# Routing of layer 1 moved into the small attention, rows sent part by part

**Trace summary.** One profiled execution on the slowest core, in us unless ns is written; L12 is line 12 of the kernel. 1 busy time (PEld: TensorE's weight loads), 2 busy tenths in 40 slices (PEclk: granted clock), 3 DMA queues, 4 the chain that ended last, 5 costly groups with the idle time before them and its releaser, 6 DMA issues. The chain is left out here.

```text
span 2579.6 us, 57350 instructions
## 1 busy us (share of the span) xinstructions
PE 2112.8 (82%) x17532; PEld 1585.9 (61%) x17532; DVE 1788.3 (69%) x5920; ACT 1329.0 (52%) x3879; POOL 1105.1 (43%) x1372
## 2 busy tenths in 40 slices
PE   3889621899999996449999999999999998999900
PEld 3479621455555553437777777777777776999900
DVE  6567473777777774677777777777777775666636
ACT  1123221466666665526666666666666664655522
POOL 1746433122222211226666666533333332566625
PEclk9899855799999998779999999999999999999955
DMA  6258553444555551210000000000000001788682
GB/s 138 70 165 241 174 158 44 46 57 53 57 55 55 55 54 46 66 32 22 22 21 21 21 21 21 15 5 4 5 4 5 4 1 38 226 242 242 206 248 83
DMA packets 176188, 196.45 MB, mean 76 GB/s; under 512 B 18096, under 2 KB 140080, under 8 KB 175664
## 3 DMA queue, kind: packets, MB, share of 16 engines
q1 hardware_dynamic: 162736, 167.48, 29.8%
q0 software_dynamic: 13312, 27.49, 3.1%
HBM read 120.46 MB, written 50.63 MB: 66 GB/s over the span
## 5 line engine op out<-in xcount | busy, mean ns | idle before, releaser
L1705 POOL TENSOR_TENSOR a_prob<-a_prob,a_rec 128x256 f32<-128x256 f32 (+1 forms) x512 | 411.3, 821 | 481.9 <-DVE a_rec L1820 481.9
L1742 ACT ACTIVATE a_prob<-a_prob,a_nmax 128x128 f32<-128x128 f32 (+1 forms) x1024 | 452.5, 444 | 278.5 <-DVE a_nmax L1807 278.5
L1212 DVE TENSOR_REDUCE f_nmax<-f_ps_s 128x2 f32<-128x512 f32 x512 | 338.3, 688 | 123.7 <-PE f_ps_s L1286 119.6
L1138 ACT ACTIVATE f_prob<-f_ps_t 128x512 f32<-128x512 f32 x512 | 299.3, 602 | 196.8 <-PE f_ps_t L1295 193.6
L1807 DVE CUSTOM_DVE_ANT_0 a_prob<-a_ps_s,a_future 128x128 f32<-128x128 f32 (+1 forms) x1024 | 304.1, 353 | 12.7 <-issue 1.9
L676 POOL DMA_INDIRECT scratch_outs<-y,places x224 | 227.1, 1014 | 80.0 <-issue 71.8
L1899 PE MATMUL a_ps_t<-ident,a_prob 128*128 128x128 f32 x1536 | 233.5, 282 | 7.3 <-ACT a_probT L1751 4.5
L1887 PE MATMUL a_ps_s<-a_kT,a_qT 64*128 64x128 f32 (+1 forms) x2048 | 237.7, 351 | 0.0
L1286 PE MATMUL f_ps_s<-f_ks,f_qs 65*128 65x256 bf16 x1024 | 204.3, 282 | 29.4 <-DVE f_nmax L1212 17.9
L1295 PE MATMUL f_ps_t<-f_qs,f_ks 68*128 68x256 bf16 x1024 | 199.1, 276 | 23.8 <-DMA f_qs<-f_mT 18.8
L808 PE MATMUL ps_y<-w,hid 128*128 128x128 f32 x1792 | 218.1, 275 | 0.2 <-issue 0.2
(11 more groups left out here) (239 smaller groups left out, 4632.1 us busy)
## 6 DMA issues: line engine op xcount, KB each, us to landing
w<-in_w SPq DMA_DIRECT2D x112, 578.0 KB, 4.1
xr<-scratch_rows SPq DMA_DIRECT2D x112, 130.0 KB, 3.5
f_qs<-f_parts SPq DMA_DIRECT2D x192, 64.0 KB
f_ks<-f_parts SPq DMA_DIRECT2D x192, 64.0 KB
scratch_xnT<-xnT_b SPq DMA_DIRECT2D x16, 256.0 KB, 2.1
scratch_x_rows<-x SPq DMA_DIRECT2D x4, 1024.0 KB, 5.5
f_slab<-scratch_xnT SPq DMA_DIRECT2D x32, 128.0 KB, 2.1
scratch_x_rows<-row SPq DMA_DIRECT2D x4, 1024.0 KB, 5.1
```

What stands on the lines that cost most here:

```text
L1138: nc.scalar.activation(prob[g % 2][:, k, :], ps_t[h % 2][:], ACT.Exp).then_inc(exp_done, 1)
L1212: nc.vector.tensor_reduce(nmax[j % 2][:, :, h], ps_s[h % 2][:].rearrange("p (r k) -> p r k", r=2), AX_X, ALU.max, negate=True).then_inc(ma ...
L1705: last = nc.gpsimd.tensor_tensor(cols, cols, over(rec[p % 2][:, q, :], (q + 1) * P, 2), ALU.mult)
L1742: last = nc.scalar.activation(prob[p % 4][:, h, cols], prob[p % 4][:, h, cols], ACT.Exp, bias=nmax[p % 2][:, q, h:h + 1], scale=-1.0, accu ...
```

**Starting point.**

| quantity | value |
|---|---|
| median of 3 runs | 2583.84 us (2576.09 to 2591.89) |
| profiled execution | 2581.53 us, span 2579.6 us |
| busy over the span | TensorE 82%, VectorE 69%, ScalarE 52%, GpSimd 43% |
| route stage, 1030 to 1060 us | TensorE 10.49, VectorE 20.48, ScalarE 21.95 us busy of 30 |
| causal attention with row transfers, 1300 to 1400 us | TensorE 98.79, GpSimd 65.51 us busy of 100 |
| GpSimd's split of an item's queries and keys (L1091, L1092, L1096) | three operations, 1161, 1156 and 1158 ns |
| batch norm statistics of one tile on VectorE (L138, L141) | 276 and 149 ns |
| load of the causal weights' high part and low part | 2.8 us on ScalarE, 6.7 us on GpSimd |

**Computes.**

```python
    x = x + s * g                      # end of layer 0
    xn = _layernorm(x, axis=-1)
    s = _L1_attn_ref(xn, ...)          # causal attention
    g = _silu(_L1_ffn_ref(xn, ...))
    x = x + s * g
...
        # _L1_ffn_ref
        x = x + _layernorm(_attention(x, Wq, bq, Wk, bk, Wv, bv, Wo, bo), ln1_g, ln1_b)
        x = x + _layernorm(_moe(x, gate_w, gate_b, W1, b1, W2, b2), ln2_g, ln2_b)
...
            probs = jax.nn.softmax(xt @ gate_w + gate_b, axis=-1)
            top_v, top_i = jax.lax.top_k(probs, K)      # K = 2
```

**Modification.** The route stage is gone. Its work is done item by item in the steps of the small attention: statistics, normalisation and logits on VectorE, power, scaling and sum on GpSimd, transposes and gate on TensorE. Four items make a part; nine parts cover the 32 items, the first and last being shorter or shifted. The choice of a part is spread over slots of two steps. Its places follow in a third. GpSimd sends the rows of each choice in two batches of four transfers, one at the end of a step and one at the start of the next. The programs of GpSimd, ScalarE and VectorE are no longer loops, and the steps go on past the last item (8 more on TensorE, 11 more on GpSimd). x1 stays in SBUF up to the join. The causal attention loads and splits its own weights at its start. The result of the causal attention gets a tensor of its own. Cut to its core, the diff is:

```diff
+FOUR = 4
+PARTS = BATCH // FOUR + 1
+PT = 2 * FOUR
...
+def part_of(b):
+    c = (b + 1) // FOUR
+    return c, 2 * (b - FOUR * c + 1)
+def part_tiles(c):
+    return 2 if c == 0 else 0, 2 if c == PARTS - 1 else PT
+def part_base(c):
+    return 2 * FOUR * c - 2
...
+                def power(b):
+                    pool.wait_ge(stats_ready, b + 1)
+                    nc.gpsimd.tensor_tensor(z_std[:], z_stats[b % 2][:, :, 1], t["eps"][:].to_broadcast([P, 2]), ALU.add)\
+                        .then_inc(shifted_var, 1)
+                    pool.wait_ge(shifted_var, b + 1)
+                    wait(pool, normed, b - 1)
+                    nc.gpsimd.tensor_tensor(z_rstd[b % 2][:], z_std[:], exponent[:], ALU.pow).then_inc(rstd_ready, 1)
+                def shift(b):
+                    tiles = row[:, 2 * b:2 * b + 2, 0:D]
+                    nc.gpsimd.tensor_tensor(tiles, tiles, over(b1[:], 2, 1), ALU.add).then_inc(x_shifted, 1)
+                def join(b):
+                    tiles = row[:, 2 * b:2 * b + 2, 0:D]
+                    pool.wait_ge(normed, b + 1)
+                    nc.gpsimd.tensor_tensor(zn[b % 2][:], zn[b % 2][:], over(g1[:], 2, 1), ALU.mult).then_inc(scaled, 1)
+                    pool.wait_ge(x_shifted, b + 1)
+                    pool.wait_ge(scaled, b + 1)
+                    nc.gpsimd.tensor_tensor(zn[b % 2][:], tiles, zn[b % 2][:], ALU.add).then_inc(x1_ready, 1)
+                    pool.wait_ge(x1_ready, b + 1)
+                    nc.gpsimd.tensor_copy(tiles, zn[b % 2][:]).then_inc(x1_kept, 1)
+                sent = [0]
+                def label(c, a):
+                    lo, hi = part_tiles(c)
+                    tiles = slice(part_base(c) + lo, part_base(c) + hi)
+                    pool.wait_ge(second_weighed if a else first_weighed, c + 1)
+                    if a:
+                        pool.wait_ge(scattered, 16 * sent[0])
+                        nc.gpsimd.iota(row[:, tiles, PLACE].bitcast(I32), pattern=[[P, hi - lo]],
+                                       base=TOKENS + P * (part_base(c) + lo), channel_multiplier=1).then_inc(placed, 1)
+                    nc.gpsimd.tensor_copy(row[:, tiles, WEIGHT], weight[:, c, a, lo:hi]).then_inc(placed, 1)
+                    pool.wait_ge(placed, 3 * c + 1 + 2 * a)
+                    pool.wait_ge(x1_kept, min(FOUR * c + 3, N))
+                def scatter(c, a, quarter):
+                    lo, hi = part_tiles(c)
+                    for u in range(max(lo, 4 * quarter), min(hi, 4 * quarter + 4)):
+                        pool.indirect_dma_start(d["rows1"], bass.IndirectOffsetOnAxis(slot[:, c, a, u:u + 1], 0),
+                                                row[:, part_base(c) + u, :], None).then_inc(scattered, 16)
+                        sent[0] += 1
+                pool.wait_ge(e_set, 6)
+                pool.wait_ge(e_in, 16 * 4)
+                def send(c, a, quarter):
+                    if not 0 <= c < PARTS:
+                        return
+                    if quarter == 0:
+                        label(c, a)
+                        if a == 0:
+                            pool.wait_ge(routed, c + 1)
+                    scatter(c, a, quarter)
+                for m in range(N + 11):
+                    j, c = m % 4, m // 4 - 2
                     if exists(m + 1):
                         split_max(m + 1, (j + 1) % 4)
+                    if m < N and j == 1:
+                        send(c, 0, 1)
+                    if m < N and j == 2:
+                        send(c, 1, 1)
+                    if exists(m - 2):
+                        shift(m - 2)
                     if exists(m + 4):
                         split(m + 4, j)
-
-                by_fours(pool, N, step)
+                    if exists(m - 2):
+                        power(m - 2)
+                        join(m - 2)
+                    if m >= N and j == 1:
+                        send(c, 0, 1)
+                    if m >= N and j == 2:
+                        send(c, 1, 1)
+                    if j == 0:
+                        send(c, 0, 0)
+                    if j == 1:
+                        send(c, 1, 0)
+                pool.wait_ge(scattered, 16 * sent[0])
...
+                            if (g, k) == (0, 3) and j == 2 and 0 <= m // 4 - 1 < PARTS:
+                                soften(m // 4 - 1)
+                            if (g, k) == (2, 3) and exists(m - 3):
+                                turned_x(m - 3)
+                for m in range(N + 8):
+                    step(m, m % 4)
...
                     dve.wait_ge(z_done, m + 1)
+                    wait(dve, xT_done, m - 1)
+                    wait(dve, x1_kept, m - 1)
+                    nc.vector.tensor_tensor(zn[m % 2][:], ps_m[:, 0:2 * D].rearrange("p (r c) -> p r c", c=D),
                                             over(bo[:], 2, 1), ALU.add).then_inc(z_ready, 1)
 
-
+                def statistics(b):
+                    dve.wait_ge(z_ready, b + 1)
+                    for i in range(2):
+                        last = nc.vector.bn_stats(z_parts[b % 2][:, i, :], zn[b % 2][:, i, :])
+                    last.then_inc(z_parted, 1)
+                    dve.wait_ge(z_parted, b + 1)
+                    for i in range(2):
+                        last = nc.vector.bn_aggr(z_stats[b % 2][:, i, :], z_parts[b % 2][:, i, :])
+                    last.then_inc(stats_ready, 1)
+                def normalise(b):
+                    dve.wait_ge(rstd_ready, b + 1)
+                    for i in range(2):
+                        last = nc.vector.tensor_scalar(zn[b % 2][:, i, :], zn[b % 2][:, i, :], z_stats[b % 2][:, i, 0:1],
+                                                       z_rstd[b % 2][:, i:i + 1], ALU.subtract, ALU.mult)
+                    last.then_inc(normed, 1)
...
+                            if (g, k) == (2, 0) and exists(m - 2):
+                                statistics(m - 2)
+                            if (g, k) == (3, 0) and exists(m - 2):
+                                normalise(m - 2)
+                            if (g, k) == (3, 2) and exists(m - 3):
+                                logits(m - 3)
+                            if j == 2 and 0 <= m // 4 - 1 < PARTS:
+                                pick_first(m // 4 - 1, 4 * g + k)
+                            if j == 3 and 0 <= m // 4 - 1 < PARTS:
+                                pick_second(m // 4 - 1, 4 * g + k)
+                            if j == 0 and 0 <= m // 4 - 2 < PARTS:
+                                locate(m // 4 - 2, 4 * g + k)
...
+                dve.wait_ge(e_set, 6)
+                dve.wait_ge(e_in, 16 * 4)
+                for m in range(N + 9):
+                    step(m, m % 4)
+                tile_table(nc, link, t, r, n_tiles, listed)
...
-                def turn_back(m):
+                def turn_back(m, j, c):
                     pe.wait_ge(on_ready, 2 * m + 2)
 
-                    if exists(m + 2):
+                    if exists(m - 2):
+                        pe.wait_ge(g_ready, m - 1)
+                        if j == 0:
+                            pe.wait_ge(counts_free, c)
+                    elif exists(m + 2):
                         pe.wait_ge(mT_ready, m + 3)
                     else:
                         wait(pe, z_ready, m)
...
+                def turn_x(m, j):
+                    pe.wait_ge(x1_ready, m - 2)
+                    if exists(m + 1):
+                        pe.wait_ge(mT_ready, m + 2)
+                    elif exists(m - 2):
+                        pe.wait_ge(z_ready, m - 1)
+                    else:
+                        pe.wait_ge(g_ready, m - 3)
+                    for r_ in range(2):
+                        last = nc.tensor.transpose(ps_m[:, r_ * P:(r_ + 1) * P], zn[(j + 1) % 2][:, r_, :], t["ident"][:])
+                    last.then_inc(xT_done, 1)
+                def gate(m, j):
+                    pe.wait_ge(xT_ready, m - 2)
+                    for r_ in range(2):
+                        last = nc.tensor.matmul(ps_m[:, r_ * EXPERTS:(r_ + 1) * EXPERTS],
+                                                xT[(j + 1) % 2][:, r_ * P:(r_ + 1) * P], gw[:], start=True, stop=True)
+                    last.then_inc(g_done, 1)
+                def counts(c):
+                    pe.wait_ge(chosen_ready, c)
+                    flat = chosen[:].rearrange("p t e -> p (t e)")
+                    nc.tensor.matmul(ps_m[:, T:T + 2 * PT * EXPERTS], t["before"][:], flat, start=True, stop=True)
+                    nc.tensor.matmul(ps_m[:, T + P:T + P + 2 * PT * EXPERTS], t["ones"][:], flat, start=True, stop=True)\
+                      .then_inc(counted, 1)
...
+                    if (g, k) == (2, 2) and exists(m - 3):
+                        turn_x(m, j)
+                    if (g, k) == (3, 1) and exists(m - 3):
+                        gate(m, j)
```

(199 more changed lines are left out.)

196 lines of the change are left out of this document (9 added, 187 removed).

**Outcome.** Slower: a run takes 0.65% more time than it did.

The kernel takes 2612.72 us (median of 20 runs, 2589.4 to 2630.09) against 2589.39 us before (20 runs, 2576.09 to 2611.58). The ratio is 1.0065, with a 95% interval of 1.0038 to 1.0093: slower by 0.65%. The profiled execution took 2606.97 us, span 2605.1.

A forecast was written before the change was run, and what follows sets the result against it. The prediction took TensorE as the small attention's limit, busy 95.54 of 100 us. From 2584 us it took 56 (stage between the attentions) and 13 (join), and added 90 (attention): 2605 us, range 2555 to 2650.

The forecast's parts named there:

- The attention: Small attention: added TensorE work 0.95 us an item, waits on GpSimd 1.5, VectorE bursts 0.35; together 2.8, 90 us added.
- The stage between the attentions: Last small-attention projection to first causal one, 114 us: an estimated 58 us left, with some twenty row transfers; gain 56.
- The join: Final join: no wait for reloaded x1 (24.64 us of issue), but later chunks keep their pace; gain 13 us.
- The transfers' place in the causal attention: Causal attention: row transfers leave it for nothing, TensorE being 98.79 of 100 us busy with them, 443.45 of 450 without.
- The way to the other side: Small attention: transfers fit behind TensorE's work; only 0.95 us an item plus 0.5 of waits, 46 us, giving 2561 us.

**Why the prediction came out in range, and where its steps missed.**

**The measured outcome.** The kernel is 0.65% slower (2612.72 us against 2589.39) because the small attention grew by 73 us, more than the 46 us won behind it and in the join. The main cause is the bunching of the row transfers. GpSimd issues eight of them around the start of one step, 1.27 us each, and everything behind them in its order comes late. Its power for the layernorm makes VectorE wait 2.1 to 2.6 us, and its split of the queries and keys falls beside VectorE's softmax product, once stretched to 2.24 us. In both cases TensorE stands about 2 us, and its clock falls. With the same transfers sent four to a step, and nothing changed but the steps in which they are issued, the attention took 591.5 us instead of 638.6 and the kernel 2562.67 us, 0.992 of the kernel before. The granted clock, averaged over the whole kernel, was 0.910 there (median of 10 runs) and 0.896 in the change (20 runs). In the traces 13 us of the 47 arose before any row transfer, so about 34 are the bunches'. How the cost divides between the late power and the late split isn't shown, as no run removed one and left the rest as it was.

**The total.** Forecast were 2605 us, 2555 to 2650, slightly slower; measured 2612.7. That it came so close is partly luck: two wrong sizes offset each other, 17 us too much for the attention and 23 us too much gain behind it.

**The attention, forecast +90 us.** Measured +73. GpSimd's late power was rightly named as the cost, but mis-sized: it was forecast for two steps in four at 3 us each, 48 us. In the loop there were three waits of 2.1 to 2.6 us and two of 0.9, 9 us in all, and 6.5 us more in the drain behind the last item. What was missed is what such a wait does to TensorE's clock. Before, the granted clock was 1.00 from 481 us to the end of the attention; after, 102 us of that stretch ran at 1.2 GHz. Up to 1050 us there were 55 row-maximum reductions in 95.6 us at the low clock, 1.74 us each, and 386 in 425.1 us at the full clock, 1.10 us each. So the low clock lost 95.6 - 55 x 1.10 = 35 us, about half of the growth. Not all of it is the bunches' doing: 41 of the 102 us lie ahead of the first row transfer, behind waits of 3.06 and 1.26 us for the DMA of the turned maxima, and by the same rates these lost 15 of the 35 us. Why the clock fell behind 1.26 us there, and not behind waits of up to 1.44 us in the kernel before, is open. At the full clock 1.10 us against 1.06 before is about 0.7 us an item for the added matmuls and the short waits, where 0.95 and 0.35 were forecast.

**The stage between the attentions, forecast 56 us won.** Measured 33. This step was mis-sized: some twenty transfers of about 1.0 us were put behind the last item. There were 36, since three parts were still to be sent, and each takes 0.97 us with 0.30 us of idle time ahead of it, 46 us in all. GpSimd's last transfer starts at 1148.4 us, 60 us after the last projection. The weights' load and split then take from 1153.5 to 1170.0. With the transfers moved back into the causal attention that stretch fell from 81.6 to 58.7 us, close to the 58 that were forecast to be left.

**The join, forecast 13 us won.** Measured 13.1: at the place of the 24.64 us wait for the reloaded x1 the chain now has 4.0, and the chunks kept their own pace.

**The transfers' place in the causal attention.** The prediction called the transfers free there. They were: with them back in it the kernel took 2550.15 us, the fastest of all, and the causal attention had not gained from losing them (1041.3 to 1042.2 us).

**The way to the other side.** Transfers that fit behind TensorE's work were to give 2561 us. With four to a step the kernel took 2562.67 us. The agreement is luck in part: the attention grew by 26 us there and not by 46, and the stretch behind it gave 34 us and not 56.

**What to carry to other kernels.**

Spread side work evenly over the steps, even on an engine with room on average: the same transfers four to a step instead of eight made this kernel 50 us faster. Look first at who waits in order for that engine's next result. Where TensorE is the limit, price a stall by what it does to the granted clock too, and look whether a low stretch lies behind the cause that you suspect or ahead of it; and before an instruction is moved out of one wait, see what its neighbours will then run beside.

**What the runs showed of the hardware.**

- In the changed kernel, waits of 1.8 to 2.5 us in a stream that keeps TensorE over 90% busy were followed by 1.2 GHz for 3 to 14 us, and one of 1.26 us by 34 us (621.5 to 655.6, TensorE busy all of it). With four transfers to a step, the clock fell for 10 us behind a wait of 0.76 us. Waits of 1.0 to 1.45 us in the kernel before had no such effect, so the length of the wait alone doesn't decide; what does isn't settled. The Trainium skill, "TensorE: Matmul & The Clock Gate", Part 1, says that the throttled state is the default and activity releases it; the falls behind waits agree with that.
- GpSimd's 3.5 us split beside VectorE's operations on SBUF held them up: 340 to 686 ns for a subtract and multiply of 128x128, 225 to 1079 ns for a product of 128x64. Moving GpSimd's power, a pair of operations of 0.9 us, ahead of the split cost 16 us of attention with eight transfers in a row and 35 us with four to a step. The Trainium skill, "SBUF — State Buffer", section "Who interferes with whom", says that VectorE's instructions with two SBUF inputs contend with a GpSimd instruction that reads SBUF. It also says that in a two-port mode, which `tensor_scalar` can enter, whoever issues first keeps the shared ports for the whole instruction. The trace agrees that these instructions are held up, by 854 ns for the product, less than one split operation of 1160 ns. But one product took 2.24 us (986.37 us in the changed kernel) beside two split operations, so a hold isn't limited to one of them. Whether the subtract and multiply ran in a two-port mode no run here shows.
- GpSimd's power of 128x2 took 0.72 us, and an indirect transfer of 128 rows held it for 0.97 us with 0.30 us more before the next.
